# Decayed attention: a lag of two pairs, and a pair of quarters in one instruction

**Profile.** The page is one execution under the profiler, slowest core; times in us unless marked ns, Lnnn a source line. Parts: engine busy times, 40 slices in busy tenths (PEclk is TensorE's granted clock), DMA queues, the critical chain, the costliest instruction groups (busy, mean ns, idle before and its releaser), DMA issues. The chain is left out here.

```text
span 477.3 us, 11617 instructions
## 1 busy us (share of the span) xinstructions
PE 389.8 (82%) x4682; PEld 258.1 (54%) x4682; DVE 319.5 (67%) x761; ACT 255.6 (54%) x423; POOL 112.8 (24%) x193
## 2 busy tenths in 40 slices
PE   2989788766678888999989988989747657998997
PEld 1676656562335445555555555556424324698896
DVE  4647374767787889999999899865754674433322
ACT  2356253260136667877877788886423544344342
POOL 3134736191520210110000000010271264111000
PEclk9999889995559989999999999999958785699999
DMA  8997655718831433445444444333200000000000
GB/s 251 364 323 186 230 144 164 249 46 260 191 92 33 97 98 77 103 121 115 107 99 126 114 98 98 91 89 91 88 1 0 2 0 2 0 2 1 12 1 11
DMA packets 31093, 49.83 MB, mean 104 GB/s; under 512 B 6480, under 2 KB 20120, under 8 KB 29144
## 3 DMA queue, kind: packets, MB, share of 16 engines
q1 hardware_dynamic: 30480, 48.84, 36.5%
q10 hardware_dynamic: 432, 0.20, 0.3%
q0 software_dynamic: 128, 0.06, 0.1%
HBM read 36.97 MB, written 12.12 MB: 103 GB/s over the span
## 5 line engine op out<-in xcount | busy, mean ns | idle before, releaser
L1487 DVE TENSOR_REDUCE tC<-ps 128x1 f32<-128x512 f32 x256 | 161.0, 684 | 24.2 <-PE ps L1268 23.9
L1466 ACT ACTIVATE arena<-ps 128x1024 f32<-128x1024 f32 x128 | 129.7, 1024 | 37.4 <-PE ps L1297 34.3
L1314 PE MATMUL ps<-arena 128*9 128x128 f32 x2048 | 81.6, 278 | 6.5 <-ACT arena L1466 5.9
L1268 PE MATMUL ps<-arena 64*128 64x512 bf16 x256 | 67.4, 413 | 2.5 <-DVE tC L1487 2.4
L1297 PE MATMUL ps<-arena 64*128 64x128 bf16 x1024 | 57.1, 220 | 0.3 <-DVE arena L821 0.3
L1314 PEld LDWEIGHTS ps<-arena 128*9 128x9 f32 x2048 | 43.7, 90 | 23.0 <-ACT arena L1466 11.5
L1297 PEld LDWEIGHTS ps<-arena 64*128 64x128 bf16 x1024 | 40.7, 95 | 13.3 <-issue 2.0
L2405 ACT ACTIVATE arena<-ps,EC 128x256 f32<-128x256 f32 x64 | 26.3, 471 | 27.9 <-PE ps L2357 27.8
L1268 PEld LDWEIGHTS ps<-arena 64*128 64x128 bf16 x256 | 18.0, 94 | 37.9 <-issue 20.9
L1597 POOL TENSOR_TENSOR tC<-tC 128x4 bf16<-128x4 f32 x16 | 3.4, 211 | 139.2 <-DVE tC L1491 139.2
L2472 DVE SCALAR_TENSOR_TENSOR xN<-ps,small,xN 128x128 f32<-128x128 f32 x32 | 9.8, 347 | 37.1 <-PE ps L2374 37.1
(11 more groups left out here) (275 smaller groups left out, 578.0 us busy)
## 6 DMA issues: line engine op xcount, KB each, us to landing
k_parts_d<-arena SPq DMA_DIRECT2D x4, 1536.0 KB, 7.2
arena<-k_parts_d SPq DMA_DIRECT2D x32, 192.0 KB
v_units<-arena SPq DMA_DIRECT2D x4, 1152.0 KB, 9.9
arena<-v_units SPq DMA_DIRECT2D x16, 288.0 KB, 6.6
arena<-in_ctx_t SPq DMA_DIRECT2D x8, 512.0 KB, 6.4
arena<-in_ctx SPq DMA_DIRECT2D x8, 512.0 KB, 8.7
arena<-k_parts_d SPq DMA_DIRECT2D x32, 128.0 KB
arena<-in_w SPq DMA_DIRECT2D x16, 256.0 KB, 3.6
```

Of the source, the lines that this page charges most:

```text
L1268: pe.matmul(bank(ring_bank("chunk", c)), q_of(n, 0)[rows, g_, :], k_slot[u][rows, g_, k_ * BANK:(k_ + 1) * BANK], start=True, stop=True).t ...
L1314: m = pe.matmul(ps[32 * h_:32 * h_ + PV_COLS, 6 * BANK:6 * BANK + 128], v_slot[u][:, kt * HQ * PV_COLS + h_ * PV_COLS:kt * HQ * PV_COLS + ...
L1466: act.activation(p_ring[k2 % 4], ps[:, 2 * BANK * (k2 % 2):2 * BANK * (k2 % 2) + 2 * BANK], ACT.Exp).then_inc(sem("exp1"), 1)
L1487: v.tensor_reduce(chunk_max[n % 2][:, at:at + 1], bank(ring_bank("chunk", c)), AX.X, ALU.max, negate=True).then_inc(sem("max_taken"), 1)
```

**Timings so far.**

- median of 3 runs: 478.97 us (478.97 to 479.83)
- profiled execution: its own time, its span: 479.17 us, 477.3 us
- busy over the span: PE, DVE, ACT, POOL: 389.8, 319.5, 255.6, 112.8 us
- 340 to 395 us: PE, DVE, ACT, POOL busy: 33.33, 34.39, 23.31, 24.56 us of 55
- granted TensorE clock, 340 to 395 us; 395 to 410 us; 440 to 477 us: 0.73; 0.50; 1.00
- copies of turned quarters (L1972), mean: 596 ns

**Computes.**

```python
scores = einsum('bhqd,bhkd->bhqk', q, k) * SCALE
decay = exp(-DECAY * abs(pos[:, None] - pos[None, :]))
esc = einsum('bhqd,bhkd->bhqk', eq, ek) * (1.0 / sqrt(HD)) * decay
attn = softmax(scores + ENT * esc, axis=-1)
...
mixed = v + SUP * a * cos(p) * sup + SUP * a * sin(p) * roll(sup, 1, axis=-1)
ctx = einsum('bhqk,bhkd->bhqd', attn, mixed)
out = ctx @ Wo.T + bo
# then a layer norm of hs + out, and the eight experts of the last part
```

**Patch.** Products, sums, maxima, subtractions and exponentials take a pair of quarters (128 x 1024) in one instruction, and their semaphores count pairs. Turns and values come two steps after the scores instead of one; TensorE alternates between turns, scores and values, and the loops on TensorE and ScalarE run one step longer. `s_sum` has six quarters instead of four, and `p2` lies in space that an earlier part left. The steps of the batches (`t_...`, `g_...`) move with the lag, and the root of the last batch's norm gets a semaphore of its own. Cut here: buffers, the order of two shared PSUM banks, unchanged lines.

```diff
+        SUMS = 6
         def turn_p_pe(pe, n):
-            pe.wait_ge(sem("c_exp"), n + 1)
+            pe.wait_ge(sem("c_exp"), n // 2 + 1)
         def l1a_pe(pe):
...
-            for k in range(PAIRS + 1):
+            for k in range(PAIRS + 2):
+                if k >= 2:
+                    turn_p_pe(pe, 2 * k - 4)
                 if k + 1 < PAIRS:
                     e_scores_pe(pe, k + 1)
                 if 0 < k < PAIRS:
                     s_scores_pe(pe, k)
-                if k > 0:
-                    turn_p_pe(pe, 2 * k - 2)
+                if k >= 3:
+                    values2_pe(pe, 2 * k - 5)
+                if k in (5, 7, 9):
+                    t_turn_norm_pe(pe, (k - 5) // 2)
                 if k == 0:
                     g_out_pe(pe, 1)
+                if k >= 2:
+                    turn_p_pe(pe, 2 * k - 3)
...
-                if k > 0:
-                    turn_p_pe(pe, 2 * k - 1)
...
+                if k in (4, 6, 8):
+                    t_turn_out_pe(pe, (k - 4) // 2)
+                if k >= 2:
+                    values2_pe(pe, 2 * k - 4)
-                if k > 0:
-                    values2_pe(pe, 2 * k - 2)
-                    values2_pe(pe, 2 * k - 1)
...
+            values2_pe(pe, 2 * PAIRS - 1)
             t_turn_x_pe(pe, 1)
             d_aff_pe(pe, 0)
-            t_project_pe(pe, 2)
+        def exps2_act(act, k):
+            act.wait_ge(sem("c_sub"), k + 1)
+            after(act, "c_pt", 2 * k - 2)
+            act.activation(pair(p2, k, 2), pair(s_sum, k, SUMS // 2), ACT.Exp).then_inc(sem("c_exp"), 1)
         def l1a_act(act):
...
+            for k in range(1, PAIRS + 2):
+                if k >= 2:
+                    turned_p_act(act, 2 * k - 4)
+                if k <= PAIRS:
+                    exps2_act(act, k - 1)
+                if k in (4, 6, 8):
+                    t_raw_act(act, (k - 4) // 2)
+                if k in (5, 7, 9):
+                    t_norm_act(act, (k - 5) // 2)
+                if k == 4:
+                    g_ekeys_act(act, 1)
+                if k >= 2:
+                    turned_p_act(act, 2 * k - 3)
...
+        def pair(buf, k, pairs):
+            return buf[:, (k % pairs) * 2 * BANK:(k % pairs + 1) * 2 * BANK]
         def decays_dve(v, k):
-            for n in (2 * k, 2 * k + 1):
-                v.wait_ge(sem("c_e"), n + 1)
-                after(v, "c_sum", n - 1)
-                v.tensor_tensor(b3(e_dec[:, (n % 2) * BANK:(n % 2 + 1) * BANK]), b3(bank(E_AT + n % 2)),
-                                bc_mid(const("decay"), 4), ALU.mult).then_inc(sem("c_dec"), 1)
+            v.wait_ge(sem("c_e"), 2 * k + 2)
+            after(v, "c_sum", k)
+            v.tensor_tensor(b3(e_dec), b3(bank(E_AT, 2 * BANK)), bc_mid(const("decay"), 8), ALU.mult
+                            ).then_inc(sem("c_dec"), 1)
         # sums_dve, maxima_dve and subtracts_pool in the same way
         def l1a_dve(v):
...
                 sums_dve(v, k)
+                if k == 5:
+                    g_sup_dve(v, 1)
+                    g_angles_dve(v, 1)
+                if k == 6:
+                    t_res_dve(v, 0)
+                    g_coefs_dve(v, 1)
+                if k == 7:
+                    t_sums4_dve(v, 0)
                 if k + 1 < PAIRS:
                     decays_dve(v, k + 1)
                 maxima_dve(v, k)
...
                 if k == 7:
                     t_norm4_dve(v, 0)
-                    t_out_norm_dve(v, 1)
-                    t_sums4_dve(v, 1)
-                    t_norm_dve(v, 2)
+            t_res_dve(v, 1)
+            t_norm_dve(v, 2)
+            t_out_norm_dve(v, 1)
+            t_sums4_dve(v, 1)
             t_norm4_dve(v, 1)
+            t_res_dve(v, 2)
```

More of the change, by code:

```diff
@@ L81, in build @@
                       ("g_s2", 1), ("g_amp3", 1), ("g_arg", 1), ("g_csin", 1), ("g_ccos", 1)],
-            "g_pool": [("g_rstd", 1), ("g_t2", 1), ("g_t1", 1), ("g_t3", 1), ("g_mixed", 1), ("g_shift", 1),
+            "g_ln_pool": [("g_rstd", 1)],
+            "g_pool": [("g_t2", 1), ("g_t1", 1), ("g_t3", 1), ("g_mixed", 1), ("g_shift", 1),
                        ("g_xbo", 1)],
@@ L1619, in carve_at @@
             return got
-        (q2T, eq2T, kx, ekx, v2T, s_sum, p2, p2T, e_dec, mix9, raw2, amp_w, o2_all, o2_T, vb_n, sup_a, sup_b) = carve_at(AT_L1A, [512, 512, 2048, 2048, 512, 2048, 2048, 1024, 1024, B * H * 9, 512, 1024, 512, 512, 512,
+        (q2T, eq2T, kx, ekx, v2T, s_sum, p2T, e_dec, mix9, raw2, amp_w, o2_all, o2_T, vb_n, sup_a, sup_b) = carve_at(AT_L1A, [512, 512, 2048, 2048, 512, SUMS * BANK, 1024, 1024, B * H * 9, 512, 1024, 512, 512, 512,
                                512, 512])
+        p2 = arena[:, Q_AT + 4 * Q_WORDS:Q_AT + 4 * Q_WORDS + 4 * BANK]
         xT2_w = arena[:, UNITS * KEYS:UNITS * KEYS + 1024]
@@ L1638, in build @@
         MISC = (5, 7)
-        MISC_ORDER = [("g_ot", 1), ("g_y", 1), ("g_xt", 1), ("t_ot", 0), ("g_v", 1), ("g_proj", 1), ("t_o2t", 0),
-                      ("t_proj", 0), ("g_sup", 1), ("t_ot", 1), ("t_o2t", 1), ("t_proj", 1),
-                      ("t_ot", 2), ("t_xt", 0), ("t_o2t", 2), ("t_xt", 1), ("d_aff", 0), ("t_proj", 2),
+        MISC_ORDER = [("g_ot", 1), ("g_y", 1), ("g_xt", 1), ("g_v", 1), ("g_proj", 1), ("t_ot", 0), ("g_sup", 1),
+                      ("t_o2t", 0), ("t_proj", 0), ("t_ot", 1), ("t_o2t", 1), ("t_proj", 1), ("t_ot", 2), ("t_xt", 0),
+                      ("t_o2t", 2), ("t_proj", 2), ("t_xt", 1), ("d_aff", 0),
                       ("d_gate_t", 0), ("d_b2", 0), ("t_ot", 3), ("t_o2t", 3), ("t_xt", 2), ("t_proj", 3), ("t_xt", 3),
@@ L1778, in e_scores_pe @@
                 pe.wait_ge(sem("g_ekx"), 4 * g + 4)
-            after(pe, "c_dec", 2 * k)
+            after(pe, "c_dec", k)
             for i_ in range(2):
@@ L1789, in s_scores_pe @@
                 pe.wait_ge(*at("g_kx", g, 4))
-            after(pe, "c_sum", 2 * k)
+            after(pe, "c_sum", k)
             for i_ in range(2):
@@ L1913, in l1a_pe @@
                 if k == 4:
-                    t_project_pe(pe, 0)
                     g_sup_pe(pe, 1)
-                if k == 7:
+                if k in (5, 7, 9):
+                    t_project_pe(pe, (k - 5) // 2)
+                if k == 8:
                     t_turn_x_pe(pe, 0)
+            values2_pe(pe, 2 * PAIRS - 1)
             t_turn_x_pe(pe, 1)
             d_aff_pe(pe, 0)
-            t_project_pe(pe, 2)
         def g_out_act(act, g):
@@ L1991, in l1a_act @@
             g_out_act(act, 1)
[L1992 to L1996, removed]
+            for k in range(1, PAIRS + 2):
[5 more added lines that the diff above has]
+                    t_raw_act(act, (k - 4) // 2)
+                if k in (5, 7, 9):
+                    t_norm_act(act, (k - 5) // 2)
[3 more added lines that the diff above has]
+                    turned_p_act(act, 2 * k - 3)
                 if k == 2:
                     g_turned_act(act, 1)
[L1999 to L2008, removed]
                 if k == 3:
                     g_values_act(act, 1)
-                    g_ekeys_act(act, 1)
                 if k == 4:
                     g_tanh_act(act, 1)
-                if k == 7:
+                if k == 5:
+                    g_sin_act(act, 1)
+                if k == 8:
                     t_x_act(act, 0)
@@ L2110, in g_sup_dve @@
                             ).then_inc(line("g_s2"), 1)
+        def pair(buf, k, pairs):
+            return buf[:, (k % pairs) * 2 * BANK:(k % pairs + 1) * 2 * BANK]
         def decays_dve(v, k):
-            for n in (2 * k, 2 * k + 1):
-                v.wait_ge(sem("c_e"), n + 1)
-                after(v, "c_sum", n - 1)
-                v.tensor_tensor(b3(e_dec[:, (n % 2) * BANK:(n % 2 + 1) * BANK]), b3(bank(E_AT + n % 2)),
-                                bc_mid(const("decay"), 4), ALU.mult).then_inc(sem("c_dec"), 1)
-        def sums_dve(v, k):
[L2121 to L2126, removed]
-        def maxima_dve(v, k):
[L2129 to L2133, removed]
+            v.wait_ge(sem("c_e"), 2 * k + 2)
+            after(v, "c_sum", k)
+            v.tensor_tensor(b3(e_dec), b3(bank(E_AT, 2 * BANK)), bc_mid(const("decay"), 8), ALU.mult
+                            ).then_inc(sem("c_dec"), 1)
+        def sums_dve(v, k):
+            v.wait_ge(sem("c_s"), 2 * k + 2)
+            v.wait_ge(sem("c_dec"), k + 1)
+            after(v, "c_exp", k - SUMS // 2 + 1)
+            v.tensor_tensor(pair(s_sum, k, SUMS // 2), bank(S_AT, 2 * BANK), e_dec, ALU.add).then_inc(sem("c_sum"), 1)
+        def maxima_dve(v, k):
+            v.wait_ge(sem("c_sum"), k + 1)
+            after(v, "c_sub", k - 3)
+            v.tensor_reduce(neg_max2[:, 8 * (k % 4):8 * (k % 4) + 8], b3(pair(s_sum, k, SUMS // 2)), AX.X, ALU.max, negate=True
+                            ).then_inc(sem("c_max"), 1)
         def t_norm_dve(v, b):
@@ L2194, in l1a_dve @@
                     g_new_dve(v, 1)
-                if k == 2:
+                if k == 1:
```

(25 more changed lines are left out.)

**Forecast.** A chain round the engines, none full, sets the pace: seven pairs at 5.9 us take 41 us, plus 5 us, some 46 in place of 54.8. Less the part given back afterwards, net 6.5 us less: 472.5 us, range 466 to 478.

**After the run.** The edit saved 3.6% of the run time.

The changed kernel takes 462.33 us (median of four runs, 459.63 to 464.52) against 479.23 us: ratio 0.9643, 95% interval 0.9587 to 0.9699. It is faster by 17 us, where 6.5 us were forecast.

The account below looks back on a forecast made before the run.

Parts of the forecast that it names:

- a small saving of overheads bought with a later first quarter: On VectorE in the attention: taking a pair at once saves only overheads, while each pair's first quarter arrives later; no size.
- With a lag of two pairs that round trip spans two pairs: In the attention, exponentials, turn, scores, sums, maxima, subtraction and back would cover two pairs, 11.8 us for both.
- About 11.8 us, or 5.9 us a pair: Attention round trip of the new order, summed from quarter times, a copy, a turn and 1.5 us of hand-overs.
- 5 us: Added to the attention's 41 us for the last batch's projections and values on VectorE and ScalarE's two table changes.
- 46: First to last sums of the attention: 41 us for seven pairs plus 5 us, in place of 54.8 us.
- 16 to 17 us between the last sums and the experts: After the attention, batch 1's norm comes after the loop, so this stretch grows from 14.2 us.
- The experts keep their time: Experts after the attention: bound by TensorE, so no change in their time.
- The way to the other side: Attention: doubled operations stay on the chain, a pair keeps 7.8 us, the tail adds 3 us: 482 us; slower 0.09.

**Why the prediction was wrong.**

The forecast was 472.5 us, 6.5 us faster, within 466 to 478; it came to 462.33 us. The direction was right, and so was the place, between the first and the last sums of the attention; the sizes were not.

**The main cause.** The gain is TensorE's order: the scores of the next pair now come right behind the first turn, and the second turn, its copy and the values follow them. With the scores put back behind the second turn the kernel took 467.95 us, and behind the values 483.34 us, no faster than the kernel before (479.35 us beside it), although the lag of two pairs and the pair-wide instructions were still there. From the first sums to the last the three orders need 37.7, 43.9 and 59.4 us. Not all of the last figure is the round trip itself: the clock was lower too (0.65), and steps of the batches stood in the way; those parts were not separated. So the gain needs the scores in this place; whether the place alone, without ScalarE's new order and the moved steps of the batches, would give all of it was not run.

**The clock is the second cause.** Between first and last sums the granted clock was 0.73 before, a mixture of the levels 1.2 and 2.4 GHz, and 0.88 after. When six multiplications of zeros were put into TensorE's wait ahead of each first turn of the kernel before, its clock there rose to 0.91 and it took 472.98 us, 6 us less. That kernel needs 50.87 us for the stretch, and up to 5.8 us of them are the zeros themselves, which held up turns whose exponentials were done. So with the clock raised first, the clock is worth 4 to 10 of the 17.1 us, and 7 to 13 are left to the order (estimates from this one trace). The two overlap, as a wait that the order takes away can't be shortened by the clock: the new order with its operations by quarters took 37.77 us for the stretch at a clock of 0.79, where the kernel before, by quarters too, took 54.82 us at 0.73. These 0.06 of clock are a third of what the zeros added, some 1 to 3 us by the same estimate. So at nearly the old clock 14 to 16 of the 17 us come from the order, and 0.88 in place of 0.79 gave the new order's stretch nothing. The experts gain another 1.8 us (68.20 us before, 66.39 us both in the changed kernel and with the zeros), since their first multiplications no longer run at half clock (eight in 1.97 us, where seven took 3.19 us). The Trainium skill's page "TensorE: Matmul & The Clock Gate" (Part 1) says that the default state of the clock is throttled and that activity releases the throttle; the run with zeros agrees, 0.73 to 0.91 by activity alone.

**The wide instructions are no cause.** The old order with pair-wide instructions alone took 483.19 us, and the new order with quarters (two instructions where the change has one) 459.39 us, against 462.33 us with pairs. The prediction had them right as a small saving of overheads bought with a later first quarter. The saving is smaller than its sums say: the two quarters' sums last 0.684 us each but overlap, and take 1.28 us together, where the pair takes 1.22 us. The Trainium skill's page "Perfetto Trace Analysis" (Optimizing Scalar/DVE Operations) says that larger operations can improve throughput if the engine is saturated, and that breaking up instructions may allow work to be completed sooner where ScalarE and VectorE are not saturated but cause bubbles on other engines. Here VectorE was busy 31 of 37.7 us, and no run shows either form to be the faster.

Point by point:

- "With a lag of two pairs that round trip spans two pairs": this step failed as a reason. It spanned two pairs before as well: in the old order the scores of pair k + 1 come after the values of pair k - 1. What changed is what the trip holds. Before, TensorE took 6.2 us from the first turn to the next scores in the step at 372.7 us of the trace (a turn, its copy, a second turn, the values, two small projections); after, 0.85 us in the step at 371.5 us. The first of these steps ran at half clock; at full clock, in the step at 379.9 us, the old order took 3.1 us, and the new one takes 0.5 to 1.0 us in all its steps.
- "About 11.8 us, or 5.9 us a pair", the round trip of the new order: the term of the sum that was mis-sized. Where it ran without disturbance, the trip took 9.66 us, 4.8 us a pair (the other four trips, with steps of the batches in between, took 10.8 to 11.2 us): three VectorE operations at 1.22 in place of 1.37 us (-0.4), the subtraction 1.90 in place of 2.08 (-0.2), exponentials 1.06 in place of 1.25 (-0.2), scores about 1.2 in place of 1.6 (-0.4, by full clock), and hand-overs about 0.6 in place of 1.5 (-0.9). Doubled quarters were taken for the price of a pair, though two quarters overlap in the trace (1.28, 2.04 and 1.14 us for sums, subtractions and exponentials), and multiplications at the old clock for the new.
- "5 us" for the last batch's own work and ScalarE's table changes: 37.7 - 7 x 4.83 = 3.9 us, close; steps of the other batches and the half clock of some steps are in it. (The first of the seven intervals is 4.57 us, and no part of a trip: the first two pairs' scores wait for no exponentials.) With the trip, 37.7 us in place of 46, which is 8.3 us of the miss.
- "16 to 17 us between the last sums and the experts": 14.57 us, so 0.3 us were given back and not 2 to 3. The forecast gave no terms for this figure, so which of them was too large stays open.
- "The experts keep their time": 1.8 us less, by the clock.
- The way to the other side, in which the wide operations stay on the chain and the pair keeps its time, did not come about: a pair costs 37.7 / 7 = 5.4 us. With pair-wide instructions alone the old order's stretch was 57.85 us in place of 54.82 in the traces, but the time is not shown to differ (ratio 1.0039, 0.9996 to 1.0082).

What stays open is what limits the changed kernel now. With the scores ahead of even the first turn, so that they wait for no new exponentials, the kernel took 463.13 us and the stretch 37.77 us: TensorE and VectorE then wait for each other for about 5 us each. Several limits lie close together, and none was shown to be the one.

**What to carry to other kernels.**

When engines with fixed orders pass work round in a ring, list what stands between the arrival of one result and the issue of the work that the next round needs, and put that work first: here the gain comes with the second turn, its copy and the values behind the scores and not ahead of them, and wider instructions are none. Price the ring with the durations of the new shape and the clock of the new density, not with those of the old. Before crediting order or clock, raise the clock of the old order by itself, see how much is left, and read from that run's trace what the added work itself holds up.

**What was not expected of the hardware.**

- Multiplications of zeros in TensorE's waits made the unchanged kernel 6 us faster (472.98 against 478.89 us), though TensorE then has more to do: 37.25 us busy in place of 33.29 between first and last sums.
- One instruction over a pair costs VectorE 1.22 us where two over a quarter each take 1.28 us back to back, 5% less, and GpSimd 1.90 us where two take 2.04 us, 7% less; neither showed in the time.
- With the scores put back behind the values the stretch grew by 21.7 us, where full-clock durations gave 8 to 9.5 us: a lower clock (0.65), a longer ring and 12.5 us of waits for steps of the batches came together.
